# Keys and values of ten heads as products of split operands in the first heads stage

## What was changed

Each of the two operands of a product is split into a high part (a copy in the fp32r type) and a low part (the operand minus the high part). A product is then the sum of three: high with high, low with high, high with low. The context is split once. The weights of heads 4 to 13 are split one tile before they are used, high parts on ScalarE, low parts on VectorE, two heads at a time. Heads 0 to 3, 14 and 15 stay as they were. The buffers lie over memory that is used later, so VectorE's batch normalisation gets a wait for the last values.

```diff
@@ -182,6 +182,8 @@
 
         wh, wl = (over(n, [P, SLOTS // 2, 2, 2, D], where) for n, where in (("wh", "xT"), ("wl", "mask")))
         ctxTh, ctxTl = over("ctxTh", [P, DC, CK], "z0"), over("ctxTl", [P, DC, CK], "o0_0")
+        w0h, w0l = (over(n, [P, 2, 2, D], "fc1", i * F) for i, n in enumerate(("w0h", "w0l")))
+        ctx0h, ctx0l = (over(n, [P, DC, CK], "pxm", i * H * KEYS) for i, n in enumerate(("ctx0h", "ctx0l")))
 
         hTm = [z[:].rearrange("p (c t) -> p c t", c=DC) for z in (z0, z1)]
         hTmh, hTml = over("hTmh", [P, DC, B * S], "xT"), over("hTml", [P, DC, B * S], "mask")
@@ -298,6 +300,7 @@
         xb2_done = sem("xb2_done")
         kv_in = [sem(f"kv_in{w}") for w in range(SLOTS)]
         ctx_hi, ctx_lo, w_hi, w_lo = (sem(n) for n in ("ctx_hi", "ctx_lo", "w_hi", "w_lo"))
+        ctx0_hi, ctx0_lo, w0_hi, w0_lo = (sem(n) for n in ("ctx0_hi", "ctx0_lo", "w0_hi", "w0_lo"))
         fc_hi, fc_lo, hTm_hi, hTm_lo, g_hi, g_lo = (
             sem(n) for n in ("fc_hi", "fc_lo", "hTm_hi", "hTm_lo", "g_hi", "g_lo"))
         m_stats, m_mv, m_eps, m_rstd, m_done = (sem(n) for n in ("m_stats", "m_mv", "m_eps", "m_rstd", "m_done"))
@@ -673,6 +676,12 @@
                 nc.scalar.copy(VW[rows_to, 0::2, hp, :].rearrange("p b a d -> p b (a d)"), vw_ps(0, w)[0:S2])\
                     .then_inc(vw_even_out, 1)
 
+            def high0(h, w):
+
+                act.wait_ge(w_in[w], (h - w) * 4 + 16)
+                act.wait_ge(vT_mm, h - w % 2)
+                nc.scalar.copy(w0h[:, w % 2], kv_of(ring[w])).then_inc(w0_hi, 1)
+
             def tile0(b, p, last=False):
 
                 i = 2 * b + p
@@ -689,12 +698,16 @@
                     bqk_copy(b, 2)
                 exp0(i, p, 1)
                 ac_copy(h1, bass.ds(h1, 1), w1)
+                if not last:
+                    high0(h1 + 2, (w1 + 2) % SLOTS)
                 if not next_tile:
                     act.wait_ge(ln_in, 16)
                     act.wait_ge(hT_mm, 2)
                     for n in range(2):
                         hT_out_of(first_hT_ps[n], n, n, 0)
                 pT0_copy(i, 2)
+                if not last:
+                    high0(h2 + 2, (w2 + 2) % SLOTS)
                 if next_tile:
                     vw_odd(h1, hp, w1)
                     vw_even0(h1, hp, w1)
@@ -733,6 +746,7 @@
             ac_copy(1, bass.ds(1, 1), 1)
             pT0_copy(0, 3)
             vw_odd(1, bass.ds(0, 1), 1)
+            nc.scalar.copy(ctx0h[:], ctxT[:]).then_inc(ctx0_hi, 1)
             q_out(1)
             vo0_copy(0)
             exp0(1, 1, 0)
@@ -1066,6 +1080,12 @@
                 dve.wait_ge(half_rs, layer + 1)
                 divide(h0, half_pm)
 
+            def low0(h, w):
+
+                dve.wait_ge(w0_hi, h - SLOTS + 1)
+                nc.vector.tensor_tensor(w0l[:, w % 2], kv_of(ring[w]), w0h[:, w % 2].bitcast(F32), ALU.subtract)\
+                    .then_inc(w0_lo, 1)
+
             def tile0(b, p, last=False):
 
                 i = 2 * b + p
@@ -1081,16 +1101,21 @@
                     bias_v_add(h2, w2, 0)
                     masked0(i + 1, 1 - p, 0)
                     residual0(i - 1)
+                    if not last:
+                        low0(h1 + 2, (w1 + 2) % SLOTS)
                     max0(i + 1, 1 - p, 0)
                     masked0(i + 1, 1 - p, 1)
                     sub0(i + 1, 1 - p, 0)
                     moments0(i - 1)
+                    if not last:
+                        low0(h2 + 2, (w2 + 2) % SLOTS)
                     vw_even(h2, hp, w2)
                     normal0(i - 1)
                     if last:
                         dve.wait_ge(x1_done, HALF)
                         batch_moments(0)
                 else:
+                    dve.wait_ge(vT_mm, H - 2)
                     batch_normal(0)
                     residual0(i - 1)
                     moments0(i - 1)
@@ -1122,6 +1147,8 @@
             max0(1, 1, 0)
             sub0(1, 1, 0)
             vw_even(1, bass.ds(0, 1), 1)
+            dve.wait_ge(ctx0_hi, 1)
+            nc.vector.tensor_tensor(ctx0l[:], ctxT[:], ctx0h[:].bitcast(F32), ALU.subtract).then_inc(ctx0_lo, 1)
             tile0(0, 1)
             dve.wait_ge(hcols1_in, 16)
             with dve.Fori(1, B - 1) as b:
@@ -1452,6 +1479,26 @@
                               skip_group_check=True)
                 last.then_inc(vT_mm, 1)
 
+            def keys0(h, w):
+
+                pe.wait_ge(w0_lo, h - SLOTS + 1)
+                pe.wait_ge(kT_out, h - w % 2)
+                pe.wait_ge(sc0_done, h - w % 2 + DC)
+                for c in range(DC):
+                    at = slice(c * K, (c + 1) * K)
+                    last = mm3(kT_ps(0, w), (w0h[:, w % 2, 0, at], w0l[:, w % 2, 0, at]), (ctx0h[:, c], ctx0l[:, c]), c, DC,
+                               skip_group_check=True)
+                last.then_inc(kT_mm, 1)
+
+            def vals0(h, w):
+
+                pe.wait_ge(vT_out, h - w % 2)
+                for c in range(DC):
+                    at = slice(c * K, (c + 1) * K)
+                    last = mm3(vT_ps(0, w), (w0h[:, w % 2, 1, at], w0l[:, w % 2, 1, at]), (ctx0h[:, c], ctx0l[:, c]), c, DC,
+                               skip_group_check=True)
+                last.then_inc(vT_mm, 1)
+
             def keys3(h, w):
 
                 pe.wait_ge(w_lo, h - SPLIT_FROM + 1)
@@ -1549,14 +1596,16 @@
                 w1, w2 = 2 * p, 2 * p + 1
                 h1, h2 = SLOTS * b + w1, SLOTS * b + w2
                 next_tile = not (last and p == 1)
-                keys(h1, w1)
-                keys(h2, w2)
+                split = some(b) and next_tile
+                keys_of, vals_of = (keys0, vals0) if split else (keys, vals)
+                keys_of(h1, w1)
+                keys_of(h2, w2)
                 if p:
                     pe.wait_ge(q0_out, DC * (b + 1 if last else b + 2))
                 turn_back0(i - 1)
                 turn0(i, p, 0)
-                vals(h1, w1)
-                vals(h2, w2)
+                vals_of(h1, w1)
+                vals_of(h2, w2)
                 turn_o0(i - 1, 1 - p)
                 turn0(i, p, 1)
                 if not next_tile:
@@ -1625,6 +1674,7 @@
             q0(1, 0)
             values0(0, 0)
             tile0(0, 1)
+            pe.wait_ge(ctx0_lo, 1)
             with pe.Fori(1, B - 1) as b:
                 tile0(b, 0)
                 tile0(b, 1)
```

## The program it belongs to

```python
# x: (4, 256, 256), ctx: (4, 64, 256)
x = layer_norm(attn0(x, ctx) @ Wo + bo + x)
for i in (1, 2):                                   # H = 16 heads, K = 128
    h = layer_norm_i(x)
    q = (h @ wq + bq).reshape(b, q_len, H, K)
    kh = (ctx @ wk + bk).reshape(b, t, H, K)       # keys
    vh = (ctx @ wv + bv).reshape(b, t, H, K)       # values
    kh, vh = concat(kh, bias_k), concat(vh, bias_v)
    w = softmax(einsum('bqhk,bthk->bhqt', q, kh) / sqrt(K))
    x = x + einsum('bhqt,bthk->bqhk', w, vh).reshape(b, q_len, H * K) @ wo + bo
h = layer_norm(x)
return x + gelu(h @ w_fc1 + b_fc1) @ w_fc2 + b_fc2
```

## Baseline

| | |
|---|---|
| time, median of 3 | 368.23 us |
| the profiled execution: time, span | 368.62 us, 366.8 us |
| busy: PE, DVE, ACT, POOL | 356.0, 266.6, 205.2, 76.2 us |
| granted TensorE clock, mean | 1.00 |
| tile 3 of the stage (56.01 to 69.47 us): PE, DVE, ACT, POOL busy | 13.34, 10.46, 9.64, 3.11 of 13.46 us |
| tile 4 of the stage (69.47 to 84.22 us): PE, DVE, ACT, POOL busy | 14.63, 11.36, 10.18, 5.97 of 14.75 us |

### Profiler output for the unedited kernel

The page is one execution under the profiler, slowest core; times in us unless marked ns, Lnnn a source line. Parts: engine busy times, 40 slices in busy tenths (PEclk is TensorE's granted clock), DMA queues, the critical chain, the costliest instruction groups (busy, mean ns, idle before and its releaser), DMA issues.

```text
span 366.8 us, 6528 instructions
## 1 busy us (share of the span) xinstructions
PE 356.0 (97%) x2156; PEld 277.4 (76%) x2156; DVE 266.6 (73%) x437; ACT 205.2 (56%) x414; POOL 76.2 (21%) x154
## 2 busy tenths in 40 slices
PE   8999999999999999999999999999999999999996
PEld 7778878778876666666788889875567666779896
DVE  1796886985978887988873586557888898484451
ACT  3466676766777524444477777753544438654320
POOL 1040522513504115211110100000111142416000
PEclk9999999999999999999999999999999999999999
DMA  7990530530501514200011666601000000000001
GB/s 232 351 241 18 170 117 2 172 110 4 167 8 35 185 69 143 89 0 0 0 47 41 172 205 203 197 4 57 0 2 0 0 0 3 0 0 30 29 2 57
DMA packets 19896, 28.98 MB, mean 79 GB/s; under 512 B 6528, under 2 KB 15520, under 8 KB 19488
## 3 DMA queue, kind: packets, MB, share of 16 engines
q1 hardware_dynamic: 18784, 28.55, 24.8%
q10 hardware_dynamic: 1088, 0.12, 0.2%
HBM read 27.58 MB, written 1.08 MB: 78 GB/s over the span
## 4 chain that ended last, share of the span: by engine, by line
PE 75%; DVE 12%; ACT 4%; issue 3%; DMA 3%; POOL 2%; DVEq 0%; POOLq 0%; ACTq 0%
PE bank L1329 29%; PE s_banks L1329 21%; PE s_banks L1334 4%; PE s_banks L1335 4%; PE s_banks L1336 4%; PE bank L1397 3%; PE bank L1657 2%; PE bank L1335 2%; PE bank L1336 2%; PE bank L1334 2%; DMA BQ<-key_terms 2%; DVE mx L1141 1%; DVE sm L1150 1%; DVE sx L1137 1%; DMA key_terms<-bq_stage 1%
## 5 line engine op out<-in xcount | busy, mean ns | idle before, releaser
L1329 PE MATMUL bank<-VW,pT 128*128 128x256 f32 (+1 forms) x256 | 59.7, 385 | 2.7 <-ACT pT L767 1.6
L1329 PE MATMUL s_banks<-AC,hT 128*128 (+1 forms) x124 | 56.2, 594 | 0.5 <-ACT hT L665 0.5
L1329 PEld LDWEIGHTS bank<-VW,pT 128*128 128x128 f32 x256 | 47.2, 190 | 12.5 <-issue 2.8
L1329 PEld LDWEIGHTS s_banks<-AC,hT 128*128 128x128 f32 x124 | 23.1, 190 | 23.1 <-issue 21.7
L443 POOL TENSOR_TENSOR ve<-mv,eps 128x1 f32<-128x1 f32 x20 | 4.0, 199 | 158.7 <-DVE mv L907 158.7
L1329 PE MATMUL s_banks<-ctxT,ring 128*128 128x256 f32 x144 | 35.1, 384 | 0.0
L1329 PE MATMUL bank<-ring,vT 128*128 128x256 f32 x128 | 33.0, 382 | 0.5
L1329 PEld LDWEIGHTS s_banks<-ctxT,ring 128*128 128x128 f32 x144 | 26.2, 190 | 5.0 <-issue 2.0
L956 DVE TENSOR_TENSOR scores_sb<-s_banks,mask 128x1024 f32<-128x1024 f32 x16 | 19.5, 1220 | 12.5 <-PE s_banks L1329 12.5
L761 ACT ACTIVATE pxm<-pxm,rs 128x64 f32<-128x64 f32 x56 | 14.9, 337 | 23.4 <-DVE rs L1152 23.4
L767 ACT COPY pT<-bank 128x512 f32<-128x512 f32 x32 | 17.4, 588 | 18.5 <-PE bank L1657 18.4
(11 more groups left out here) (168 smaller groups left out, 810.0 us busy)
## 6 DMA issues: line engine op xcount, KB each, us to landing
ring<-in_heads_dram SPq DMA_DIRECT2D x20, 512.0 KB, 3.5
ring<-in_heads_dram SPq DMA_DIRECT2D x24, 256.0 KB, 3.0
BQ<-key_terms SPq DMA_DIRECT2D x8, 512.0 KB, 3.8
fc<-in_fc_dram SPq DMA_DIRECT2D x2, 1024.0 KB, 6.5
X<-in_x_tok_dram SPq DMA_DIRECT2D x1, 1024.0 KB, 10.5
out_dram<-X SPq DMA_DIRECT2D x8, 128.0 KB, 1.9
xT<-in_xT_dram SPq DMA_DIRECT2D x1, 768.0 KB, 11.6
rows<-in_rows_dram SPq DMA_DIRECT2D x4, 128.0 KB, 8.1
```

What stands on the lines that cost most here:

```text
L1329: return nc.tensor.matmul(out, lhsT, rhs, start=(k == 0), stop=(k == n - 1), **kw)
```

## On the chip

The edit hardly moved the run time (-0.44%).

| | before | after |
|---|---|---|
| time, median | 368.23 us (6 runs, 368.16 to 369.16) | 366.53 us (6 runs, 366.21 to 367.87) |
| profiled execution: time, span | 368.62, 366.8 us | 366.23, 364.4 us |
| busy: PE, DVE, ACT, POOL | 356.0, 266.6, 205.2, 76.2 us | 353.0, 274.4, 210.5, 80.9 us |

The ratio is 0.9956, 95% interval 0.9937 to 0.9975: faster by 0.9 to 2.3 us. TensorE's busy time falls by 3.0 us; VectorE gets 7.8 us more and ScalarE 5.3 us.

The account below looks back on a forecast made before the run. The prediction took TensorE to be the limit in the first heads stage, if the other engines keep up. Its sum was 368.2 - 3.0 (shorter products) + 1.35 (ScalarE's copy) = 366.6 us, range 365.2 to 368.0.

Parts of the forecast that it names:

- The saving, 3.0 us: TensorE, first heads stage: twelve split products replace four f32 ones, 0.30 us less per block, two blocks in five tiles.
- The price on ScalarE, 1.35 us: Second high copy ahead of the two VW copies: 0.62 us against 0.38 idle, about 0.27 with issue, in five tiles.
- VectorE's subtractions hidden: Per tile, two subtractions, 1.39 us together, fit in VectorE's 1.85 us wait for scores; results due a tile later.
- The one-time split of the context hidden: Splitting the context once falls into idle time, so nothing was charged for it.
- The saving passes on: After the first heads stage: the next chain starts from its last scores, so the stage's saving reaches the kernel time.
- The strongest way to the other side: In-order queues pile up, a whole copy (0.62 us) reaches TensorE in five tiles: 369.7 us; slower by over 0.3%: 0.09.

## Looking back

### Why the prediction was right, and where its sizes were off

Forecast were 366.6 us, range 365.2 to 368.0; measured 366.53 us, ratio 0.9956 (0.9937 to 0.9975).

The main cause of the gain is the shorter product on the engine that sets the pace. Keys and values of ten heads take less of TensorE's time as three split products than as one f32 product. With all the splitting work kept and the products put back to f32, the first heads stage's six tiles took 76.71 us against 73.71 us for the change: the products alone are worth 3.00 us. Against them stand 0.89 us, which is what the splitting work costs when its output isn't used (76.71 against 75.82 us before).

- **The saving, 3.0 us.** Forecast: 0.30 us per block of four products, two blocks in each of five tiles. Measured 3.00 us. The size was read from the second layer, which already made split products of the same shape, 0.12 us apart; in the new place they step by the same 0.12 us. The Trainium skill, page FP8 and Floating Point Precision, section TensorE Precision Notes, says that a true fp32 product is four passes, high and low parts multiplied each with each. By that rule three of the four would leave three quarters of 1.73 us, an estimate of 1.30 us; the trace shows 1.42, so the rule gives the direction, and the measured step gives the size.
- **The price on ScalarE, 1.35 us.** Forecast: the second high copy stands ahead of two copies that the next product waits for, has only 0.38 us of idle time to hide in, and costs 0.27 us in each of five tiles. The mechanism held: TensorE's gap ahead of the second head's value-output product grew to 0.29 us in all five tiles that do splitting work, fell back with this one copy moved behind, and tiles grew by 0.25 to 0.32 us when another copy was put beside it. The size was too high. The copy was charged with its full length, but it starts 0.10 us before the end of the copy ahead of it, so it pushed the copies of the first head's value-output product back by 0.17 us (from 0.96 to 1.13 us after the copy ahead started), and four tiles lost about that: their gap went from 0.12 to 0.29 us. The first of the five had 0.28 us of idle time there, not 0.38, and a gap of only 0.02 us; it lost 0.25 us. With the products put back to f32 and the splitting kept, the tiles were longer by 0.89 us in all, instead of 1.35.
- **VectorE's subtractions hidden.** Forecast: VectorE waits 1.85 us for the scores of each tile, which holds the two subtractions. Right for the time: without them four tiles of the loop kept their length within 0.05 us. But 1.85 us was read from one tile; two of the five waited 1.40 and 1.42 us, and after the change the wait was down to 0.52 us in one of these and gone in the other. The results were not due a whole tile later either: at the end of the third of the six tiles the second subtraction ends at 67.30 us, and TensorE starts the products of that head at 67.63. Asking for both low parts ahead of the first split product cost the tile before it 0.77 us, and once ScalarE's gap was gone, one tile's turn of the attention output waited 0.21 us for VectorE.
- **The one-time split of the context hidden.** The trace shows no cost: ScalarE's idle time ahead of its next work fell from 1.39 to 0.56 us there, and the first of the six tiles started at 25.96 us after and 25.97 before.
- **The saving passes on.** The stage is 2.11 us shorter, and a write of the key terms at the stage's end starts at 113.26 instead of 115.37 us, 2.11 us earlier. The profiled executions differ by 2.39 us and the medians by 1.70 us. Single runs spread from 366.21 to 367.87 us, so the closeness of 366.6 to 366.53 is partly luck: the price was forecast too high by 0.46 us, and the medians show 0.4 us less than the stage saved. With the measured price in the sum, 368.2 - 3.0 + 0.9, the forecast would have been 366.1 us.

The strongest way to the other side was that a whole copy more, 0.62 us, reaches TensorE in every tile, for instance by a late second low part. It did not happen: the gap in each of the five tiles was 0.29 us in all, and TensorE's matmuls waited for no low part.

### What to carry to other kernels

Where the chain of waits runs unbroken through one engine, price a cheaper form of its work by the steps between instructions in that chain, best from another stage of the same kernel that already uses the form. Then price the preparing work by its place in the in-order list: a copy of 0.62 us cost about 0.17 us a tile right ahead of a result that the busy engine was about to wait for. With that one copy moved behind the result, the first of the six tiles, which does all of the splitting work and gets none of the shorter products, took 13.35 us, as before the change (13.36). The kernel went from the change's ratio of 0.9956 (0.9937 to 0.9975) to 0.9924 (0.9909 to 0.9940), with the stage 0.70 us shorter in the traces; the intervals overlap a little. Read the slack of every tile too, not of one: VectorE's was 1.85 us in one tile and 1.42 in the next, and there it was used up.

### What I had not expected of the hardware

GpSimd slows down beside the new subtractions. In the rows of GpSimd's groups from 41 us to the end of the stage, its 128x1 addition takes 545 ns on average after the change, and 192 ns before it. In the kernel that leaves out the low parts in the loop it is back at 191 ns. First the change, in the timeline of tile 3's end, then the group in the change and in the kernel without the low parts (line, operation, count, busy us, mean ns):

```profile
66.64 0.66 DVE L1086 TENSOR_TENSOR w0l<-ring,w0h 128x512 fp32r<-128x512 f32 x1
66.81 0.55 POOL L446 TENSOR_TENSOR ve<-mv,eps 128x1 f32<-128x1 f32 x1 [7.55 <-DVE mv L921]
```

```profile
L446 POOL TENSOR_TENSOR ve<-mv,eps 128x1 f32<-128x1 f32 x4 | 2.2, 545 | 29.5 <-DVE mv L921 29.5
L446 POOL TENSOR_TENSOR ve<-mv,eps 128x1 f32<-128x1 f32 x4 | 0.8, 191 | 33.3 <-DVE mv L921 33.3
```

The addition starts while the subtraction runs and ends at 67.36 us, 0.06 us after it. The Trainium skill, page SBUF — State Buffer, section SBUF: two separate sides, says that a VectorE operation with two inputs in SBUF and a GpSimd operation that reads SBUF share a port pair under an exclusive lock, and that the later one is blocked. The trace agrees, with 545 against 191 ns. It cost this kernel nothing that the tiles show, since the same tiles without the subtractions were as long. These four additions are 1.4 of the 4.7 us that GpSimd's busy time grew by; other groups became longer or shorter (one of 128x256 went from 618 to 1267 ns, another from 1317 to 1097), and what each of them met is not shown here.
